# Output projection, norm and router logits run behind the attention, and the causal mask is added on VectorE

### What is the reference?

```python
def _layernorm(x, axis=-1, eps=1e-05):
    m = jnp.mean(x, axis=axis, keepdims=True)
    v = jnp.var(x, axis=axis, keepdims=True)
    return (x - m) / jnp.sqrt(v + eps)
...
        attn = jnp.einsum('bhqd,bhkd->bhqk', q, k) * scale
        attn = jax.nn.softmax(attn, axis=-1)
        tril = jnp.tril(jnp.ones((Tl, Tl), dtype=attn.dtype))
        attn = attn * tril[None, None, :, :]
        out = jnp.einsum('bhqk,bhkd->bhqd', attn, v)
        o = out.transpose(0, 2, 1, 3).reshape(Bsz, Tl, h)
        return o @ Wo + bo
...
        router_logits = jnp.einsum('TD,DE->TE', x, gate)
...
        att = jnp.where(causal[None, None, :, :], jnp.float32(-1000000000.0), att)
        att = jax.nn.softmax(att, axis=-1)
        out = jnp.einsum('bhqk,bhkd->bhqd', att, v)
        out = jnp.transpose(out, (0, 2, 1, 3)).reshape(b, s, d)
        return jnp.einsum('bsd,od->bso', out, w_out)
...
    x = _layernorm(x + _L0_attn_ref(x, L0_attn_Wq, L0_attn_bq, L0_attn_Wk, L0_attn_bk, L0_attn_Wv, L0_attn_bv, L0_attn_Wo, L0_attn_bo), axis=-1)
    x = _layernorm(x + _L0_ffn_ref(x, L0_ffn_gate, L0_ffn_gate_up_proj, L0_ffn_down_proj), axis=-1)
    x = _layernorm(x + _L1_attn_ref(x, L1_attn_w_project, L1_attn_w_out), axis=-1)
    x = _layernorm(x + _L1_ffn_ref(x, L1_ffn_gate_w, L1_ffn_w1, L1_ffn_b1, L1_ffn_w2, L1_ffn_b2), axis=-1)
```

### What was edited?

`attn_out` is gone, and `attend` becomes `attend_out`. The work of batch entry b that followed the attention is cut into steps numbered q = 0 to 17, one for each chunk of the next entry's attention (16 chunks, and the rest in the entry after it); entry 3's steps run after the last group. A list `ring`, made when the kernel is built, gives the score banks in turn to row scores, turned maxima, projection (`y`), transposes (`t`) and logits (`l`); an entry names the semaphore that says that the bank has been read. The softmax sums are inverted by batch entry, stored to DRAM and loaded back with a broadcast over 16 partitions in place of the spreading matmul; numerators go from SBUF to SBUF. In the causal attention the bf16 mask matmuls are gone, the score ring has four single banks in place of two double ones, row scores and column scores alternate by head, and one VectorE instruction per head adds the mask `hide` in the bank and takes the maximum. The semaphore between TensorE and ScalarE counts every column-score matmul, no longer every second. The loads of `gate_up` and `down` are now both issued in `route`. Class `Norm` and `rows_of` only move.

```diff
--- before.py
+++ after.py
...
+def attend_out(nc, stage, qd, kd, v, causal, rd, x, wo, bo, gate, x_out, xT_out, logits):
...
+    NB = 5 if causal else 6
     NPAIR = KC * G // 2
-    NST = KC * G
     LOADS = 9
     QK, QKM = 3 * HD, 3 * HD + 2
-    MAXPOS = 2
+    NST = KC * G
     STEP = QK if causal else P // 2
     SETS = 2 if causal else 1
+    NROW = NST if causal else NPAIR
+    BANKS = 4 if causal else 2
+    AROUND = NG * KC
     with ExitStack() as ctx:
         m = Parts(nc, ctx, stage)
         qs = [m.sb(f"q{g}", [P, G if causal else G // 2, T], F32R) for g in range(NB)]
@@ -291,20 +353,30 @@
         osb = [m.sb(f"o{g}", [P, T]) for g in range(NG)]
...
         if causal:
-            ident_b = m.sb("ident_b", [P, P], BF16)
-            rmask = m.sb("rmask", [P, P], BF16)
+            hide = m.sb("hide", [P, T])
         else:
...
         s_mhi, s_mlo = m.sem("maxima_hi"), m.sem("maxima_lo")
@@ -321,10 +393,79 @@
         s_pv = m.sem("pv_done")
...
+        def before(i, c):
+            a = i * KC + c
+            return [(a // AROUND - 1 - n, a % AROUND + n * AROUND) for n in range(2) if a // AROUND - 1 - n >= 0]
+        ring, place = [], {}
+        def fills(name, sem, value):
+            place[name] = len(ring)
+            ring.append((sem, value))
+        def row_fills(i, c):
+            for k in range(NROW // KC):
+                fills(("rows", i, c * (NROW // KC) + k), s_mx, i * NROW + c * (NROW // KC) + k + 1)
+        def behind_fills(b, q):
+            if causal:
+                if q in (10, 11):
+                    fills(("y", b, q - 10), nm.s_r, b * BT + 2 * (q - 9))
+                elif q in (15, 16):
+                    fills(("t", b, q - 15), s_xT, b * DC + q - 14)
+            elif q == 10:
+                fills(("y", b), nm.s_r, b * BT + BT)
+            elif q == 15:
+                fills(("t", b), s_xT, b * DC + DC)
+            if q == 17:
+                fills(("l", b), s_lc, b + 1)
+        for i in range(-2, GROUPS):
+            for c in range(KC):
+                if i + 2 < GROUPS:
+                    row_fills(i + 2, c)
+                if c == 0 and -1 <= i < GROUPS - 1:
+                    fills(("maxima", i + 1), s_mc, i + 2)
+                if i >= 0:
+                    for b, q in before(i, c):
+                        behind_fills(b, q)
+        for b, first in ((B - 2, AROUND), (B - 1, 0)):
+            for q in range(first, 18):
+                behind_fills(b, q)
+        def bank(*name):
+            return pS[place[name] % BANKS]
+        def y_part(b, h):
+            return bank("y", b, h)[:, :] if causal else bank("y", b)[:, h * T:(h + 1) * T]
+        def t_part(b, c):
+            return bank("t", b, c)[:, :] if causal else bank("t", b)[:, c * T:(c + 1) * T]
+        def turned_in(i):
+            return bank("maxima", i)[0:4 * KC * 2, 0:P]
         @block.sync
         def _(sp):
@@ -353,66 +494,126 @@
                     sp.dma_start(qs[i % NB][base:base + 2, planes, :].bitcast(F32),
...
+            def o_move(i):
+                g, b = i % NG, i // NG
+                half = (g % 2) * (P // 2)
+                if b > 1:
+                    sp.wait_ge(s_oT, (b - 1) * DC)
                 sp.wait_ge(s_o, i + 1)
-                sp.dma_start(o[i], osb[i % NG][:, :]).then_inc(s_os[i % NG], 16)
+                sp.dma_start(sums[b % 2][g * 2 * HD:(g + 1) * 2 * HD, :], osb[g][1:P:2 * HD, :]).then_inc(s_os[g], 16)
+                sp.dma_start(num[b % 2][half:half + P // 2, g // 2, :], osb[g][0:P:2, :]).then_inc(s_os[g], 16)
...
+                sp.dma_start(rd[b].rearrange("h (a t) -> (h a) t", a=8), sums[b % 2][:, :]).then_inc(s_rst, 16)
+            def inverses_in(b):
+                if b > 0:
+                    sp.wait_ge(s_oT, b * DC)
+                sp.wait_ge(s_rst, (b + 1) * 16)
+                for c in range(DC):
+                    sp.dma_start(share[:, c, :], rd[b, c * NH // DC:(c + 1) * NH // DC, :].rearrange("h (a t) -> h a t", a=1)
+                                 .broadcast_to((NH // DC, HD, T))).then_inc(s_rd, 16)
...
+            def row_scores(i, c, p, u):
                 r = i % NB
-                W = (c + 1) * P if causal else T
-                k = c * 2 + p
-                out = pS[(i * (NPAIR + 1) + (k if k < MAXPOS else k + 1)) % 2]
-                if k == MAXPOS + 1:
-                    wait(pe, s_mc, i)
-                else:
-                    wait(pe, s_mx, i * NPAIR + k - (0 if k == MAXPOS else 1))
...
-                        pe.matmul(out[:, u, c * P:W], ident_b[:, :], rmask[:, :], start=True, stop=False, skip_group_check=True)
...
-                    if causal:
...
                 pe.wait_ge(s_mlo, i + 1)
-                pe.wait_ge(s_mx, min(i + 1, GROUPS - 1) * NPAIR + (1 if i + 1 < GROUPS else 0))
-                pe.transpose(pS[((i + 1) * (NPAIR + 1) + MAXPOS) % 2][0:4 * KC * 2, 0, 0:P], mh[i % 2][:, :, :, :].rearrange("p u s k -> p (u s k)").bitcast(F32), ident[:, :]).then_inc(s_mt, 1)
-            def col_scores(i, c, p):
+                bank_free("maxima", i)
...
+            def col_scores(i, c, p, u):
                 r = i % NB
-                n = i * NST + c * G + 2 * p
+                n = i * NST + c * G + 2 * p + u
                 lo = c * P if causal else 0
-                for u in range(2):
-                    wait(pe, s_exp, n + u - 2)
-                    rows = slice(0, 2 * QKM) if causal else slice(u * P // 2, u * P // 2 + QKM)
-                    last = pe.matmul(pST[(n + u) % 3][:, lo:T], ks[r][rows, p, c * P:(c + 1) * P],
-                                     qs[r][rows, 2 * u + p if causal else p, lo:T], start=True, stop=True)
-                last.then_inc(s_st, 1)
+                wait(pe, s_exp, n - 2)
+                rows = slice(0, 2 * QKM) if causal else slice(u * P // 2, u * P // 2 + QKM)
...
+            def pair(i, c, p):
+                more = i + 2 < GROUPS
+                if causal:
+                    for u in range(2):
+                        col_scores(i, c, p, u)
+                        if more:
+                            row_scores(i + 2, c, p, u)
+                else:
+                    for u in range(2):
+                        col_scores(i, c, p, u)
+                    for u in range(2 if more else 0):
+                        row_scores(i + 2, c, p, u)
...
+            def output(b, h):
+                if h == 0:
+                    pe.wait_ge(s_oT, (b + 1) * DC)
+                if h == 0 or causal:
+                    bank_free(*(("y", b, h) if causal else ("y", b)))
+                for t in range(2):
+                    for c in range(DC):
+                        last = pe.matmul(y_part(b, h)[:, t * D:(t + 1) * D], oT[:, c, (2 * h + t) * P:(2 * h + t + 1) * P], wsb[:, c, :],
+                                         start=(c == 0), stop=(c == DC - 1))
+                last.then_inc(s_y, 1)
...
+            def behind(b, q):
+                if q == 10:
+                    output(b, 0)
+                if q == (11 if causal else 10):
+                    output(b, 1)
+                if q == 15:
+                    turn(b, 0)
+                if q == (16 if causal else 15):
+                    turn(b, 1)
+                if q == 17:
+                    router(b)
             pe.wait_ge(s_set, 1)
...
+            def turned(b, c):
+                act.wait_ge(s_tp, b * DC + c + 1)
+                wait(act, s_lg, b)
+                if xT_out is not None:
+                    wait(act, s_xTo, b * 16)
+                act.copy(xT[:, c, :], t_part(b, c)).then_inc(s_xT, 1)
...
                         if i + 1 < GROUPS:
...
+                    for b, q in before(i, c):
...
+            def maxima(i, c):
+                for p in range(2):
+                    if causal:
+                        for u in range(2):
+                            k = c * G + 2 * p + u
+                            dve.wait_ge(s_s, i * NROW + k + 1)
+                            if k == 0 and i >= 2:
+                                dve.wait_ge(s_mlo, i - 1)
+                            scores = bank("rows", i, k)[:, 0:(c + 1) * P]
+                            dve.tensor_tensor_reduce(scores, scores, hide[:, T - (c + 1) * P:T], 1.0, 2 * NEG, ALU.add, ALU.max,
+                                                     mx[i % 2][:, u, p * KC + c:p * KC + c + 1]).then_inc(s_mx, 1)
+                    else:
+                        k = c * 2 + p
+                        dve.wait_ge(s_s, i * NROW + k + 1)
...
+            def invert(b):
+                for g in range(NG):
+                    dve.wait_ge(s_os[g], (b + 1) * 32)
+                dve.reciprocal(sums[b % 2][:, :], sums[b % 2][:, :]).then_inc(s_rec, 1)
+            def products(b):
+                dve.wait_ge(s_rd, (b + 1) * 32)
+                wait(dve, s_y, b * 2)
+                for c in range(DC):
```

(170 more changed lines are left out.)

653 lines of the change are left out of this document (255 added, 398 removed).

### Where does the old version spend its time?

The page is one execution under the profiler, slowest core; times in us unless marked ns, Lnnn a source line. Parts: engine busy times, 40 slices in busy tenths (PEclk is TensorE's granted clock), DMA queues, the critical chain, the costliest instruction groups (busy, mean ns, idle before and its releaser), DMA issues. The chain is left out here.

```text
span 1223.5 us, 17962 instructions
## 1 busy us (share of the span) xinstructions
PE 953.9 (78%) x5608; PEld 610.8 (50%) x5609; DVE 626.5 (51%) x1150; ACT 458.9 (38%) x1036; POOL 441.7 (36%) x676
## 2 busy tenths in 40 slices
PE   8739999995932588888705762999999695999996
PEld 4413333331721466666503331555554274899996
DVE  4556888851628544444324543565552263444444
ACT  2205878882001333333201110465665113544442
POOL 4813454553300356555377703123332014500000
PEclk9956999997855799999956785699997586999999
DMA  6876555305660144444544757755520527200000
GB/s 189 250 128 101 97 118 99 70 28 170 152 258 0 37 136 135 134 130 126 129 155 134 245 184 139 116 110 119 110 67 27 170 104 237 83 18 1 17 17 17
DMA packets 103666, 139.42 MB, mean 114 GB/s; under 512 B 27856, under 2 KB 67408, under 8 KB 103376
## 3 DMA queue, kind: packets, MB, share of 16 engines
q1 hardware_dynamic: 94944, 107.44, 34.4%
q0 software_dynamic: 7680, 20.98, 6.6%
q10 hardware_dynamic: 976, 10.16, 2.6%
HBM read 85.59 MB, written 52.43 MB: 113 GB/s over the span
## 5 line engine op out<-in xcount | busy, mean ns | idle before, releaser
L528 DVE TENSOR_REDUCE a_mx<-a_pS 128x2 f32<-128x1024 f32 (+3 forms) x256 | 257.3, 1024 | 113.9 <-PE a_pS L394 72.0
L505 ACT ACTIVATE a_pt<-a_pST 128x512 f32<-128x512 f32 (+3 forms) x512 | 236.6, 514 | 121.2 <-PE a_pST L413 116.4
L413 PE MATMUL a_pST<-a_q,a_k 50*128 50x512 f32 (+4 forms) x512 | 158.4, 450 | 10.8 <-ACT a_pt L505 10.1
L413 PEld LDWEIGHTS a_pST<-a_q,a_k 50*128 50x128 f32 (+1 forms) x512 | 77.8, 199 | 121.2 <-ACT a_pt L505 95.2
L585 POOL TENSOR_SCALAR_AFFINE_SELECT a_pt<-a_pt 128x512 f32<-128x512 f32 x128 | 81.3, 635 | 115.9 <-ACT a_pt L505 111.6
L1196 POOL DMA_INDIRECT e_xin<-x,e_cur x96 | 94.0, 979 | 75.7 <-POOL e_cur L1193 55.2
L418 PE MATMUL a_pO<-a_pt,a_v 128*32 128x512 f32 (+3 forms) x1024 | 102.9, 476 | 1.8 <-POOL a_pt L585 1.4
L1632 DVE TENSOR_TENSOR f_h_low<-f_h,f_h_high 128x512 fp32r<-128x512 f32 x64 | 51.9, 813 | 98.5 <-ACT f_h_high L1579 98.5
L398 PE MATMUL a_pS<-a_k,a_q 48*128 48x512 f32 x256 | 66.0, 466 | 26.0 <-DMA a_vr<-v 18.8
L1127 PE MATMUL e_pG<-moe_gate_up,e_xT 128*128 x384 | 83.2, 341 | 2.7 <-DVE e_xT L1176 1.9
L394 PE MATMUL a_pS<-a_k,a_q 96*128 96x128 f32 (+3 forms) x256 | 77.6, 388 | 0.0
(11 more groups left out here) (193 smaller groups left out, 1644.8 us busy)
## 6 DMA issues: line engine op xcount, KB each, us to landing
expert_rows<-e_yout SPq DMA_DIRECT2D x24, 512.0 KB, 3.2
a_q<-q_parts SPq DMA_DIRECT2D x64, 128.0 KB, 4.1
a_k<-k_parts SPq DMA_DIRECT2D x64, 128.0 KB, 4.3
attended<-a_o SPq DMA_DIRECT2D x32, 256.0 KB, 2.1
moe_gate_up<-gate_up ACTq DMA_DIRECT2D x1, 6144.0 KB, 18.9
a_q<-q_parts SPq DMA_DIRECT2D x64, 64.0 KB, 4.3
a_k<-k_parts SPq DMA_DIRECT2D x64, 64.0 KB, 4.3
a_vr<-v SPq DMA_DIRECT2D x32, 128.0 KB, 4.5
```

Source lines behind the costliest of these rows:

```text
L413: last = pe.matmul(pST[(n + u) % 3][:, lo:T], ks[r][rows, p, c * P:(c + 1) * P], qs[r][rows, 2 * u + p if causal else p, lo:T], start=True ...
L505: act.activation(pt[c][:, j, lo:T], pST[n % 3][:, lo:T], ACT.Exp, scale=SCALE).then_inc(s_exp, 1)
L528: dve.tensor_reduce(mx[i % 2][:, :, p * KC + c], out[:, :, 0:W], AX.X, ALU.max).then_inc(s_mx, 1)
```

### What were the times without the change?

| | before |
|---|---|
| time, median of three runs | 1223.42 us (1217.02 to 1226.06) |
| the profiled execution | 1225.26 us, span 1223.5 us |
| TensorE matmul busy | 953.9 us, 78% of the span |
| VectorE busy | 626.5 us, 51% |
| ScalarE busy | 458.9 us, 38% |
| GpSimd busy | 441.7 us, 36% |
| granted TensorE clock, mean | 0.847 of full speed |

### What did the forecast say?

It took TensorE to pace the first attention and often wait for exp in the second. 58 us gained in output stages minus 23 in the first attention gave 35 us, so 1188 us, 8 in 10 between 1158 and 1218.

### What happened to the run time?

New time over old: 0.9731, so faster.

The changed kernel took 1190.22 us (median of four, 1188.34 to 1190.88) against 1224.04 us of the kernel before: a ratio of 0.9731, 95% interval 0.969 to 0.9772. Run again beside the kernel before on another chip it took 1187.23 us, a ratio of 0.9743 (0.9684 to 0.9801). Some executions of a kernel ran at a lower granted TensorE clock and took over 1.5% longer than its fastest; medians and ratios here leave them out.

What follows compares the result with a forecast made beforehand.

Steps and rivals of the forecast that it cites:

- two shorter output stages: The `attn_out` stages behind both attentions, about 60 us each: each layer gains about 29 us, 58 in all.
- The output stages' remainders, the tails: Behind each attention only the last entry's chain stays, from the sums' DRAM trip to the logits: 31 us.
- The first attention pays 20 us of TensorE's work and 3 us of waits in a ring of two buffers: First attention, paced by TensorE: three entries' projection, transposes and logits add 20 us, ring waits some 3 us.
- The second attention is even, as the work should mostly fit: Second attention: TensorE's queue often waits for exp, so the moved work mostly fits; taken as even.
- The mask's removal: Second attention: the mask matmuls go; named without a size of its own, within the term taken as even.
- VectorE's share, 7.8 us in a group: Second attention: VectorE's work grows to an estimated 7.8 us per group, against some 11 us that a group lasts.
- The way to end slower: Second attention: fused add and maximum takes twice a plain add, adding about 100 us, near 1290; slower by over 1%: 0.08.

### Why the time came out as forecast, and the account of it did not

The forecast was 1188 us, and the measured time 1190.22 us. Its sum was 58 us gained from two shorter output stages, minus 23 us paid in the first attention, with the second attention even. The total held; one step of it failed, and with it the account of where the gain comes from. That the second attention still came out even was luck: two terms of nearly 30 us, which the forecast did not have, cancelled there.

**The main cause is the mask, not the overlap.** The causal attention's new form alone (its causal mask added on VectorE, a ring of four single score banks, scores head by head), with the output stage behind a barrier as before, took 1189.81 us, a ratio to the kernel before of 0.9769; the changed kernel's were 0.9731 and 0.9743. With the mask's matmuls put back into that kernel it took 1210.9 us (0.9968). So taking 256 mask matmuls from TensorE is worth 21 us, by the ratios 24, of that kernel's gain of 27, and running the output behind the attention adds 3 to 5 us, which the intervals don't tell from nothing. By the traces, with the mask off TensorE the overlap brings layer 2 nothing (230.1 against 230.2 and 228.8 us) and layer 1 4 to 5 us. With the mask still on TensorE it shortened layer 2 by 10 us (254.4 to 244.1), but 5.9 us of that is a start in which the clock rose earlier, and only one execution of that kernel ran at a like clock. Of the mask's share in the traces, 13.2 us lie in the groups (155.4 to 142.2 us from the first to the last copy out of `a_pO`) and 10.9 in the start; only 5 to 6 us of the start came in every trace with mask matmuls.

**The output stages' remainders, the tails: right.** Forecast 31 us each in place of 60; 30.1 and 31.0 us measured.

**The first attention pays 20 us of TensorE's work and 3 us of waits in a ring of two buffers: right in its main term.** First to last `a_pO` copy grew by 25.6 us. With the inverted softmax sums loaded ahead of a group's other loads it took 192.5 us, against 172.2 in the new form without any output step: 20.3 us for 20 us of matmuls. The other 5 us came from the inverted sums: VectorE stood for them 5.6 us, so a bank of the ring came free late and TensorE stood 4.2 us, and its clock fell to 1.2 GHz for 3.4 us behind the first stall; with the sums loaded ahead the two waits were 1.7 and 1.4 us, and the clock stayed up. (Doing the moved matmuls twice added 21 us more, but some 5 to 6 us of it were a lower clock.) The start was 4.7 us shorter, as the clock rose about 107 us into the execution and not at 115; the kernel with the output apart had the short start as well (37.0 us), so it isn't the overlap's.

**The second attention is even, as the work should mostly fit: this step failed.** The attention did come out even, 199.2 us against 198.9 from first scores to last `a_pO` copy, but as the difference of two large terms. Without any output step in it the new form took 142.2 us from the first to the last `a_pO` copy against 164.8 before, and 28.0 us against 34.1 up to the first. The steps of three entries then put 30 us back (142.2 to 172.4), for 20 us of matmuls. The matmuls do not fit in the waits for exp: with the sums loaded ahead, at the full clock, the first entry's 6.8 us of matmuls lengthened its three groups by 7.2 us. Most of the rest is standing: where the projection waits, TensorE idles 4 us for inverted sums that were queued behind nine other loads and for VectorE's backlog, and the clock falls to 1.2 GHz for 3.4 us, at the second projection for 6.8. Loading the sums first took 7 to 9 us off this attention, and would have taken more but for 13.7 us at 1.2 GHz elsewhere in it. TensorE's waits in the steady group were read as free room, but a step that stands in its one queue, in order, pushes back all that follows: scores, then exp, then the next scores.

**The mask's removal was priced at nothing of its own.** The forecast named it beside the work that comes in, inside the term it took as even. A mask matmul widened the spacing of TensorE's score matmuls by 0.07 to 0.14 us; of a group's 10.41 us it made 0.88. The start took 33.0, 34.1 and 38.9 us in the traces with mask matmuls and 26.8 to 28.0 in the five without.

**VectorE's share, 7.8 us in a group: nearly right.** The spacing of the fused add and maximum gives 7.2 us. The way to end slower, an instruction twice as costly as a plain add, did not come: 0.65 us from one to the next at 512 columns, about the 0.69 us of a plain add.

### What carries over to other kernels?

A forecast that hits can still have its terms wrong: take each part of a change alone before crediting one. Work moved behind another stage gains only what that stage can hide; where its engines hand work round in a short ring, price every moved matmul in full and add the halt of the in-order queue at each step's first wait. Short matmuls that only set up a bank cost a slot each on the engine that has none to spare, and an engine that reads the bank anyway may do their job within its own pass. Compare traces stretch by stretch with the granted clock beside them: a start or a stretch at the lower clock can be as large as the effect.

### What did the runs show of the hardware that was not expected?

- The busy time of the fused add and maximum with its accumulator read overstates the engine's use: 0.73 and 0.14 us by duration, 0.65 us by spacing.
- In the two traces of the changed kernel the four waits of 2.5 to 4.5 us ahead of a projection in the second attention each came with 3.4 or 6.8 us at 1.2 GHz, so a wait cost more than its length; with the sums loaded ahead these waits were 0.4 and 0.8 us and the clock stayed at 1.00 there.
- The clock also fell where TensorE never stood. Five stretches of 13.7 to 17.1 us at 1.2 GHz in the midst of an attention, in three of the edited kernels and not in the two traces of the changed kernel, each had TensorE busy throughout, and each began in the last microsecond of an entry's router-logit matmuls (8 or 32 columns) or within 2 us behind them. Those of the second attention cost 5.2 and 7.6 us where it could be read. Why they follow some of these matmuls and not others is open.
- The time from the first scores to the clock's rise differed by 12 us between seven traces of the same code (27 to 39 us), and the start of the first attention with it.
- A bf16 mask matmul of 128 columns between fp32r matmuls widened the spacing by 0.07 to 0.14 us, though its start is 0.04 us ahead of the next one's.
